# Layer 0 attention: row maxima turned whole and split while leaving PSUM, x and weights on one load queue, and extra multiplies of ones on TensorE

**Trace summary.** The page is one execution under the profiler, slowest core; times in us unless marked ns, Lnnn a source line. Parts: engine busy times, 40 slices in busy tenths (PEclk is TensorE's granted clock), DMA queues, the critical chain, the costliest instruction groups (busy, mean ns, idle before and its releaser), DMA issues. The chain is left out here.

```text
span 426.0 us, 6944 instructions; the slowest of 8 cores (420.0 to 426.0 us)
## 1 busy us (share of the span) xinstructions
PE 377.4 (89%) x2616; PEld 234.4 (55%) x2616; DVE 294.0 (69%) x503; ACT 218.4 (51%) x369; POOL 130.2 (31%) x112
## 2 busy tenths in 40 slices
PE   9698489899999999886799879579899999999986
PEld 9374144434534444343678767465375575565575
DVE  1545985846789788032374768818999999998763
ACT  1123143245677677755166656347655555578411
POOL 0005997000000000000055401307564554667300
PEclk9799855557999999998899999979999999999999
DMA  7734510331142000000096007543534574532110
GB/s 169 225 115 123 98 30 2 65 59 29 36 76 44 3 5 2 3 0 2 0 270 226 1 6 179 136 113 75 138 75 116 138 193 118 131 93 55 26 49 26
DMA packets 21517, 34.62 MB, mean 81 GB/s; under 512 B 4904, under 2 KB 12072, under 8 KB 21356
## 3 DMA queue, kind: packets, MB, share of 16 engines
q1 hardware_dynamic: 20392, 32.58, 31.1%
q10 hardware_dynamic: 1092, 1.59, 1.4%
HBM read 14.96 MB, written 0.72 MB: 37 GB/s over the span
## 5 line engine op out<-in xcount | busy, mean ns | idle before, releaser
L595 ACT ACTIVATE a_probs<-psum 128x512 f32<-128x512 f32 (+2 forms) x160 | 80.2, 555 | 54.2 <-PE psum L664 29.2
L487 DVE TENSOR_REDUCE a_part_max<-psum 128x2 f32<-128x1024 f32 (+2 forms) x80 | 86.4, 1114 | 19.3 <-PE psum L664 10.8
L1264 ACT ACTIVATE arena<-psum 128x896 f32<-128x896 f32 (+4 forms) x48 | 38.9, 810 | 48.1 <-PE psum L1533 47.5
L1230 POOL TENSOR_TENSOR arena<-arena,keep_sb 128x128 f32<-128x128 f32 x64 | 51.0, 814 | 30.0 <-ACT arena L1286 30.0
L1354 DVE TENSOR_TENSOR arena<-arena 128x896 f32<-128x896 f32 (+6 forms) x52 | 48.2, 927 | 3.5 <-PE psum L1554 1.2
L656 PE MATMUL psum<-a_q,a_k 50*128 50x512 f32 (+3 forms) x192 | 44.3, 473 | 5.5 <-ACT a_probs L595 5.0
L747 PE MATMUL psum<-a_probs,a_values 128*17 128x512 f32 (+3 forms) x384 | 45.9, 553 | 1.4 <-ACT a_out_sb L607 1.1
L656 PE MATMUL psum<-a_k,a_q 48*128 48x512 f32 (+3 forms) x192 | 43.8, 488 | 3.5 <-DVE a_part_max L487 3.4
L1906 POOL CAST keys_hh<-arena 112x1024 fp32r<-112x1024 f32 x1 | 1.0, 1038 | 145.0 <-DMA arena<-key_aux 145.0
L656 PEld LDWEIGHTS psum<-a_q,a_k 50*128 50x128 f32 x192 | 20.0, 205 | 43.3 <-ACT a_probs L595 38.7
L1532 PE MATMUL psum<-queries,keys_hh 128*128 128x512 f32 (+4 forms) x96 | 36.9, 390 | 7.3 <-DMA queries<-a_q_low 6.5
(11 more groups left out here) (192 smaller groups left out, 690.9 us busy)
## 6 DMA issues: line engine op xcount, KB each, us to landing
keys_hh<-a_k_high SPq DMA_DIRECT2D x26, 128.0 KB, 2.3
queries<-a_q_high SPq DMA_DIRECT2D x26, 128.0 KB, 2.4
a_raw<-w SPq DMA_DIRECT2D x3, 768.0 KB, 9.8
arena<-wq SPq DMA_DIRECT2D x1, 2048.0 KB, 14.4
a_wo<-wo SPq DMA_DIRECT2D x8, 256.0 KB, 2.9
queries<-a_q_low SPq DMA_DIRECT2D x13, 128.0 KB, 2.4
keys_la<-a_k_low SPq DMA_DIRECT2D x12, 128.0 KB, 3.1
rows<-x SPq DMA_DIRECT2D x4, 256.0 KB, 9.5
```

The source lines that it names most:

```text
L487: nc.vector.reduce_max(part_max[:, u % 2, s, :, pair:pair + per, qb], scores, AXIS.X).then_inc(free, 1)
L595: nc.scalar.activation(to[:, pair:pair + per, par, :], ring_bank(step, per * (512 - q0)).rearrange("k (b n) -> k b n", b=per), ACT.Exp, sc ...
L1230: nc.gpsimd.tensor_tensor(part, part, keep[:, :].unsqueeze(1).broadcast_to([P, REP, OB]), ALU.mult).then_inc(masks_done, 1)
L1264: nc.scalar.activation(to, scores, ACT.Tanh, scale=1.0 / (30.0 * HD1 ** 0.5)).then_inc(tanhs_done, 1)
```

**Old kernel.**

| | before |
|---|---|
| three runs, us | 427.86, 431.7, 443.52 (median 431.7) |
| profiled execution, us | 427.75 (span of its slowest core 426.0) |
| spans of the 8 cores, us | 420.0 to 426.0 |
| granted TensorE clock, mean of each core | 0.916 to 0.935 |
| busy share PE, DVE, ACT, POOL | 89%, 69%, 51%, 31% |

**Task.**

```python
def _L0_attn_ref(x, wq, wk, wv, wo):          # 16 heads of 16, 1024 rows
    q = (x @ wq.T).reshape(b, s, H, HD).transpose(0, 2, 1, 3)
    k = (x @ wk.T).reshape(b, s, H, HD).transpose(0, 2, 1, 3)
    v = (x @ wv.T).reshape(b, s, H, HD).transpose(0, 2, 1, 3)
    scores = jnp.einsum('bhqd,bhkd->bhqk', q, k) / np.sqrt(HD)
    scores = jnp.where(causal, scores, -jnp.inf)
    prob = jax.nn.softmax(scores, axis=-1)
    out = jnp.einsum('bhqk,bhkd->bhqd', prob, v)
    return out @ wo.T
...
x = x + _L0_attn_ref(_layernorm(x, axis=-1), ...)
x = x + _L0_ffn_ref(_layernorm(x, axis=-1), ...)   # ternary weights
x = x + _L1_attn_ref(_layernorm(x, axis=-1), ...)
x = x + _L1_ffn_ref(_layernorm(x, axis=-1), ...)
```

**Change tried.** The negated maxima are turned whole (16 columns in place of 32), and VectorE splits them into high and low while it reads PSUM. The rows go out in four DMAs per unit in place of two; for unit 0 ScalarE's queue issues two of them and SP's the others. The loads of wqk and wv move from ScalarE's queue to SP's, wqk behind the first two of the four loads of x, wv behind all four. The planning function emits "busy" entries, multiplies of ones, where it reckons with a wait of TensorE between the last projection and the first couple, or after the last mix; three more stand ahead of projection 0. While the turn of unit 0 is pending it places no further maxima. The square roots of row group 1 and those of the next norm move in ScalarE's order, and the low part of the next norm moves in VectorE's order. Some assumed times of the planning function change.

```diff
@@ -151,7 +151,7 @@
 
 
     PE_COLUMN, MIX_COLUMN, DVE_COLUMN, ACT_COLUMN = 0.62, 1.75, 1.07, 0.75
-    HOP, MAX_LAG = 200.0, 4300.0
+    HOP, MAX_LAG, BUSY = 200.0, 4300.0, 280.0
     order = []
     pe, dve, act = 0.0, 0.0, 0.0
     slot_free, exp_end, mix_end = [0.0, 0.0], [], []
@@ -163,7 +163,7 @@
     to_project, what_slot = [], {}
     last_unit = len(units) - 1
     group_last = {last: g for g, (_, _, _, last) in enumerate(groups)}
-    loaded = lambda u: (14700.0, 22700.0, 36000.0, 36000.0, 55000.0)[u] if u < 5 else 0.0
+    loaded = lambda u: (12500.0, 20000.0, 37000.0, 37000.0, 55000.0)[u] if u < 5 else 0.0
     scores_cost = lambda per, width, masked: per * (width * PE_COLUMN + 60.0 + (90.0 if masked else 0.0))
 
     def ready_tail(entry):
@@ -180,6 +180,8 @@
         pending = [(max(now, neg_at[t]), 0, ("turn", t)) for t in turns] + [(max(now, out_at[o]), 1, ("out", o)) for o in outs]
         if scales:
             pending.append((max(now, 12000.0), 0, scales[0]))
+        elif 0 in turns:
+            pass
         elif u <= last_unit:
             pending.append((max(now, loaded(u)), 2, ("max", u, i)))
         elif not turns:
@@ -205,11 +207,13 @@
         if not choices:
             return order
         start, _, kind, what = min(choices, key=lambda c: (c[0], c[1]))
+        if next_project == projections and (next_couple == 0 or next_mix == len(groups)) and start - pe > BUSY + HOP:
+            order.append(("busy", int((start - pe - HOP) / BUSY)))
         if kind == "project":
             order.append(("project", next_project))
             if next_project in (0, 3):
                 order += [("sum", n) for n in ((0, 1) if next_project == 0 else (2,))]
-            pe = start + 1720.0
+            pe = start + 1860.0
             act = max(act, pe + HOP) + 600.0
             evacuated.append(act + 900.0)
             next_project += 1
@@ -301,8 +305,8 @@
         raw = [sb(f"raw{n}", [P, HC * DM]) for n in range(3)]
         mask_q, mask_k, eye = sb("mask_q", [P, 2, P], BF16), sb("mask_k", [P, 2, P], BF16), sb("eye", [P, TILE], BF16)
         part_max = sb("part_max", [P, 2, HALVES, 2, 2, 4])
-        neg_max, neg_parts = sb("neg_max", [P, 4 * QUAD]), sb("neg_parts", [P, 2, 2, 2 * QUAD])
-        max_sb = sb("max_sb", [8 * QUAD, P], FP32R)
+        neg_max = sb("neg_max", [P, 4 * QUAD])
+        max_parts_sb = [sb(f"max_{part}", [4 * QUAD, P], FP32R) for part in ("high", "low")]
         recip = sb("recip", [P, 2, 4, QUAD])
         ones, small = sb("ones", [P, P]), sb("small", [P, 2])
         sums, half_scale, minus_half = sb("sums", [P, 3]), sb("half_scale", [P, 3]), sb("minus_half", [P, 3])
@@ -411,19 +415,23 @@
                             dst, of = q3[to, halves[0]:halves[-1] + 1, pair, :], src.rearrange("d (a n) -> d a n", n=512)
                         issuer.dma_start(dst.bitcast(FP32), of).then_inc(moved_of(quad, halves[0]), 16)
 
-            def put_max(issuer, u):
+            def put_max(issuer, u, parities=range(2)):
 
                 quad, half = UNITS[u]
-                issuer.wait_ge(max_copied, u + 1)
-                for par in range(2):
-                    at = TILE * par + MAX_ROW
-                    issuer.dma_start(q3[at:at + 2, half, 2 * quad:2 * quad + 2, :].rearrange("r h n -> r (h n)").bitcast(FP32),
-                                     max_sb[16 * par:16 * par + 16, :].bitcast(FP32)).then_inc(max_rows, 16)
+                issuer.wait_ge(max_copied, 2 * u + 2)
+                for par in parities:
+                    for part in range(2):
+                        at = TILE * par + MAX_ROW + part
+                        issuer.dma_start(q3[at:at + 1, half, 2 * quad:2 * quad + 2, :].rearrange("r h n -> r (h n)").bitcast(FP32),
+                                         max_parts_sb[part][2 * QUAD * par:2 * QUAD * par + 2 * QUAD, :].bitcast(FP32))\
+                            .then_inc(max_rows, 16)
 
             @block.sync
             def _(sp):
                 for n, arrived in enumerate(x_in):
                     sp.dma_start(x[:, 2 * n:2 * n + 2, :], x_dram[:, 2 * n:2 * n + 2, :]).then_inc(arrived, 16)
+                    if n in (1, 3):
+                        sp.dma_start(weights[n // 2], weights_dram[n // 2]).then_inc(weight_in[n // 2], 16)
                 for to, of in zip(stage, tables_dram):
                     sp.dma_start(to, of).then_inc(tables_in, 16)
                 sp.wait_ge(ones_set, 1)
@@ -443,6 +451,7 @@
                         move(sp, quad, (0, 1), which, part)
 
                 move_quad(1, Q)
+                put_max(sp, 0, (1,))
                 move_quad(1, K)
                 for u in range(1, NU):
                     put_max(sp, u)
@@ -492,18 +501,17 @@
                     segs = UNITS[u][1] + 1
                     nc.vector.tensor_reduce(neg_max[:, :], part_max[:, u % 2, 0:segs, :, :, :].rearrange("p s a b q -> p (a b q) s"),
                                             axis=AXIS.X, op=ALU.max, negate=True).then_inc(neg_ready, 1)
-                    whole = neg_max[:, :].rearrange("p (a n) -> p a n", a=2)
-                    dve.wait_ge(neg_ready, 3 * u + 1)
-                    nc.vector.tensor_copy(neg_parts[:, :, 0, :].bitcast(FP32R), whole).then_inc(neg_ready, 1)
-                    dve.wait_ge(neg_ready, 3 * u + 2)
-                    nc.vector.tensor_tensor(neg_parts[:, :, 1, :], whole, neg_parts[:, :, 0, :], ALU.subtract).then_inc(neg_ready, 1)
 
                 def turn_max(n, u):
                     if u > 0:
 
-                        dve.wait_ge(max_rows, 32 * u)
-                    nc.vector.tensor_copy(max_sb[:, :], slot(n)[0:8 * QUAD, 0, 0:P]).then_inc(max_copied, 1)
-                    dve.wait_ge(max_copied, u + 1)
+                        dve.wait_ge(max_rows, 64 * u)
+                    turned_max, (high, low) = slot(n)[0:4 * QUAD, 0, 0:P], max_parts_sb
+                    nc.vector.tensor_copy(high[:, :], turned_max).then_inc(max_copied, 1)
+
+                    dve.wait_ge(max_copied, 2 * u + 1)
+                    nc.vector.tensor_tensor(low[:, :], turned_max, high[:, :].bitcast(FP32), ALU.subtract).then_inc(max_copied, 1)
+                    dve.wait_ge(max_copied, 2 * u + 2)
                     dve.sem_inc(free, 1)
 
                 def take_out(n, u):
@@ -565,7 +573,7 @@
                         if rest == ["out", LAST]:
                             invert_rows(nc, dve, next_rows, 0)
                             normalise_rows(nc, dve, next_rows, 0, next_xn)
-                low_rows(nc, dve, next_rows, 0, LAST_NORM)
+                            low_rows(nc, dve, next_rows, 0, LAST_NORM)
 
             @block.scalar
             def _(act):
@@ -606,13 +614,11 @@
                         act.wait_ge(filled, number["out", u - 2] + 1)
                     nc.scalar.activation(out_sb[:, u % 2, :], psum[:, OUT, :], ACT.Copy).then_inc(outs_copied, 1)
 
-                for n, to in enumerate(weights):
-                    act.dma_start(to, weights_dram[n]).then_inc(weight_in[n], 16)
                 act.wait_ge(warm, 1)
                 nc.scalar.activation(small[:, 1:2], small[:, 0:1], ACT.Sqrt)
-                for group in range(2):
-                    root_rows(nc, act, rows, group)
+                root_rows(nc, act, rows, 0)
                 high_rows(nc, act, rows, 0, NORM_BANKS[0])
+                root_rows(nc, act, rows, 1)
                 for kind, *rest in ORDER:
                     if kind == "project":
                         evacuate(*rest)
@@ -622,14 +628,14 @@
                             move(act, 0, (half,), K, part, heads)
                     elif kind == "couple":
                         if rest[0] == 0:
-                            put_max(act, 0)
+                            put_max(act, 0, (0,))
                         exps(*rest)
-                        if rest[0] + 1 == len(COUPLES):
-                            root_rows(nc, act, next_rows, 0)
                     elif kind == "mix":
                         u, kb = GROUPS[rest[0]][:2]
                         if kb + 1 == blocks(u):
                             copy_out(u)
+                            if u == LAST:
+                                root_rows(nc, act, next_rows, 0)
                     elif kind == "item" and rest[0] == "pair":
                         j = rest[1]
                         act.wait_ge(filled, number["pair", j] + 1)
@@ -683,9 +689,8 @@
                         last = scores(of, banks, mask_q if s == half else None, None, qb, s, pair, per, width, MAX_ROW, False)
                     elif kind == "turn":
 
-                        pe.wait_ge(neg_ready, 3 * of + 3)
-                        last = nc.tensor.transpose(bank[0:8 * QUAD, 0, 0:P], neg_parts[:, :, :, :].rearrange("p a r n -> p (a r n)"),
-                                                   ident[:, :])
+                        pe.wait_ge(neg_ready, of + 1)
```

(15 more changed lines are left out.)

**Estimate beforehand.** The prediction took TensorE to bound the first attention, for a long stretch at half clock. Its terms, 3 + 10 + 2 + 1 = 16 us off about 429, gave 413 us, with 403 to 426 in 8 cases of 10.

**Outcome.** Faster: a run takes 2.8% less time than it did.

| | before | after |
|---|---|---|
| time, median us | 430.7 | 417.6 |
| ratio after / before | | 0.9723 (95% interval 0.9657 to 0.9788) |
| spans of the 8 cores, us | 420.0 to 426.0 | 407.4 to 413.2 |
| mean granted clock of a core | 0.916 to 0.935 | 0.938 to 0.958 |

The kernel became about 2.8% faster: 13.1 us by the medians, about 12 us by the ratio. The 430.7 us are the median of four executions, one more than in the table before. In some executions the cores of one half of the chip (0 to 3, or 4 to 7) run some per cent longer at a lower granted clock; the ratios leave such executions out, and where a profile caught one, only the other half's cores are used.

The account below looks back on a forecast made before the run.

Parts of the forecast that it names:

- the split: Before unit 0's turn: subtraction off the path, successors on 16 partitions with one PSUM source, 0.3 us each; about 3 us.
- the clock: First attention: wait gone and gaps filled, clock likely stays up past 50 us; worth 10 to 15 us, counted as 10.
- the start: Before projection 0: x ahead of the weights and three more multiplies bring 3 us, row DMAs may swallow one; counted 2.
- the end of the attention: End of the attention: the later order is worth about 1 us; the extra multiplies there cost nothing much.
- The price of the clock: From 60 to 100 us: 40 us would shrink to about 25 for TensorE; VectorE allows less, so 10 to 15 us.
- the 27 us of VectorE work: From 60 to 100 us: VectorE's work of about 27 us needs 30 at its 88% busy rate, limiting the clock's gain.
- The filling: First attention: multiplies of ones fill remaining gaps to keep the clock up; ends with the first couple, clock may fall in unit 1.
- a way to lose: First couples: multiplies in nonexistent waits push them back some 10 us, clock falls anyway; about 438 us; slower by over 2%: 0.07.

**Why the prediction was right in the time and wrong in its largest term.**

The prediction was 413 us (403 to 426), by 3 us for the split, 10 for the clock, 2 for the start and 1 for the end of the attention. The kernel went from 430.7 to 417.6 us. The direction and the range held; the shares did not.

The main cause is the way in which the row maxima are split. Before, VectorE split them with a cast and a subtraction that have all operands in SBUF, while GpSimd worked through 4.16 us instructions on the ternary weights. The subtraction of 128x16 elements took 3.23 us there and 0.17 us in the later units, when GpSimd was idle. From the last projection to the turn of unit 0 (the transposition of its maxima on TensorE) that was 6.6 us; now, with PSUM as a source, it is 2.4 us. With the old split put back into the changed kernel the ratio to before went from 0.9723 to 0.9925, and the new split alone in the kernel before gave 0.9884, 5.0 us.

The new split also works on 16 partitions in place of 128, and no run separates that from the PSUM source. But a subtraction of 128x512 elements with one input in PSUM and one in SBUF takes 0.69 us in the changed kernel both before GpSimd starts (core 3, at 26.88 us) and under its 4.16 us instruction (at 45.69 us), so the smaller number of partitions is not needed.

The Trainium skill, page "SBUF — State Buffer", section "SBUF: two separate sides", says that VectorE and GpSimd share one pair of SBUF ports as a lock, and that a VectorE instruction with two SBUF inputs blocks against a GpSimd instruction that reads SBUF. The trace agrees: a 3.24 us subtraction under GpSimd's work, 0.28 us for the one with PSUM as one input. It differs in one point: the subtraction ended 0.84 us ahead of GpSimd's record (47.67 + 3.24 = 50.91 against 47.59 + 4.16 = 51.75, with the old split put back).

Point by point:

- The split was put at 3 us, by 0.3 us for each of its two halves; they take 0.27 and 0.28 us. Its wait measured 4.2 us less in the changed kernel and 3.6 us less alone. Mechanism and path were right; the term was somewhat small.
- The clock was put at 10 us, on the step that with the wait gone and the gaps filled the clock would stay up past 50 us. That step failed. Behind the turn the clock fell on all eight cores, between about 45 and 66 us, and the time at half clock went only from 42.7 to 30.7 us (medians); the stretch from the turn to the last exponential got 2.5 us shorter. What gave these 12 us less at half clock is not shown: the new split alone left 41.0 us, and in the changed kernel it is 30.7 us without the multiplies and with the old loads as well, so the reordered plan is what is left, or the scatter: with the old order at the end put back, which cannot act there, it was 37.7 us.
- The price of the clock was right at its lower end: the prediction had 10 to 15 us for 40 us, and single cores of the kernel before, of the change and of the kernel with more multiplies take 132.0, 135.2, 139.6 and 144.7 us for the stretch at 0, 17.1, 30.7 and 49.4 us of half clock, which is (144.7 - 132.0) / 49.4 = 0.26 us for each. One reading in that working was off: the 27 us of VectorE work is the row of 80 to 120 us, and from 60 to 100 us it is 25.25 us. With 22 more multiplies, in the waits behind the turn and between units 0 and 1, the clock held from the turn on and the ratio was 0.9533, 8 us less than the change: of the 10 us that were to be had, the change left 7.6.
- The filling was taken to matter. Without any of the added multiplies the ratio was 0.9702, against 0.9723 with them, at the same 30.7 us of half clock. Three multiplies ahead of projection 0 and five ahead of unit 0's second pass of scores are not what decides. On two cores the clock fell at 45 to 46 us, among the five; on the others later, on two of them only at 66 us, where the change puts none.
- The start was put at 2 us, through the loads and three multiplies. Projection 0 did begin 2.8 us earlier, and at full clock in place of half; that gave another 1.8 us until TensorE takes the third sum of the weights' magnitudes (36.2 to 31.6 us from the start). With the old loads in the changed kernel projection 0 was 1.6 us later, so the loads give this much. Without the multiplies it began at 14.5 us, as good as the 14.4 of the change, so they give nothing; the other 1.2 us was not separated, and ScalarE's order is what is left. But the turn came at 45.2 us with the old loads, as good as the 45.0 of the change. The prediction kept one of 3 us back for the DMAs that move query and key rows; what took it was the clock, for which the start had no such term: in the changed kernel it fell at about 32 us on six of eight cores, and from that sum to the turn these took 13.2 to 16.1 us, where cores at full clock took 11.6, as seven of eight did with the old loads. In all the turn came 6.8 us earlier than before (51.8 to 45.0). The clock at projection 0 held without the multiplies as well as with the old loads, so neither of these alone is what holds it.
- The end was put at 1 us and gave 3.1 us (last exponential to the first product of the feed-forward part), with 1.4 more in the stretch behind it. With the old order put back it was 12.9 in place of 10.8 us, and 215.0 in place of 213.7 us: 3.4 us. The term was sized a third of what it is, since a 1.28 us table load ahead of the last copy out and the low part of the next norm behind the last additions were both in the chain, and the prediction priced neither by a row. The other 1.0 us (13.9 to 12.9) is not separated.

So the sum of 16 us came near the 12 to 13 us measured by luck: the clock's shortfall of some 7 us was partly made up by the split, the start and the end.

The prediction also named a way to lose: the multiplies stand in waits that do not exist and push the first couples of scores back by some 10 us, while the clock falls all the same. The clock did fall, but the push did not show: the stretch behind the turn took 0.8 us more with the multiplies than without (139.6 and 138.8 us at the same 30.7 us of half clock).

**What to carry to other kernels.**

A tiny VectorE instruction that takes microseconds is worth a look at what GpSimd does at that moment; moving one operand to PSUM took it out of the way here. A filling of TensorE's waits that stopped short brought nothing here, and one that also covered the waits behind the turn and between units 0 and 1 brought 8 us: check the granted clock behind the last filled wait, not in it, and on every core. Time won early can be lost to a new dip of the clock a few microseconds later. The seam between two parts of a kernel deserves its own timeline: a table load one place too early and a small instruction one place too late cost 3.4 us here.

**What the runs showed of the hardware that was not expected.**

- With five multiplies in the waits behind the last projection the clock still fell, on cores 0 and 4 only at 66 us, on cores 1 and 5 at about 46 us; with 22 more it stayed at 1.00 on seven cores from the turn of unit 0 to the last exponential. The windows of core 0 in the changed kernel show how it fell there:

```profile
60.00:64.00 4.00, 3.32 (x48) 1.62 (x44) 3.64 (x4) 1.79 (x5) 3.92 (x1) 1.00 0.02 4
64.00:66.00 2.00, 0.93 (x5) 0.51 (x5) 1.93 (x5) 0.00 (x0) 2.00 (x1) 0.96 0.00 0
66.00:68.00 2.00, 1.83 (x25) 1.65 (x26) 1.27 (x4) 0.00 (x0) 1.43 (x1) 0.50 0.01 2
```

  TensorE was busy for 0.93 of 2 us between units 0 and 1, and then granted 0.50, which is 1.2 of 2.4 GHz, although it was busy again. The Trainium skill, page "TensorE: Matmul & The Clock Gate", section "What's actually happening", says that activity releases a clock that is halved by default; the trace agrees, with the fall behind the low stretch and with the clock of 1.00 on those seven cores once the waits were filled.
- One program gives its cores quite different shares of half clock: in the changed kernel 17.1 to 41.0 us behind the turn on the eight cores of one execution, and 135.2 to 143.2 us for the same work.
- The length of a wait does not tell by itself whether the clock falls behind it. At the third sum of the weights' magnitudes, waits of 1.50 to 2.50 us were followed by a fall on six cores of the changed kernel, one of 1.79 us was not; with the old loads the clock held on seven cores behind waits of up to 2.81 us.
- Half clock cost more ahead of the turn than behind it: from that sum to the turn 10.2 us at half clock cost 16.1 - 11.6 = 4.5 us, 0.44 for each, against 0.26 behind the turn.
